# Moving the halo copies of a chunk from behind the next chunk's variance to the end of its own iteration

## The chip, the cores and the metric

The kernel runs on one core of one Trainium2 chip. The metric is device time in microseconds of one execution. The kernel before takes 758.46 us, the median of 3 runs (755.94 to 759.42).

## The reference

The input is `x`, 2048 images of 64 channels, 16 x 16 pixels, float32. The program computes `x + conv(gn(x))`:

```python
g = v.reshape(B_, 32, C_ // 32, H_, W_)         # _gn: groups of 2 channels
((g - mean(g)) / sqrt(var(g) + 1e-5)).reshape(v.shape)
# the convolution, on the normalised image
xp = jnp.pad(x, ((0, 0), (0, 0), (1, 1), (1, 1)))
xp = xp.at[:, :, DST_R, DST_C].set(xp[:, :, SRC_R, SRC_C])    # 30 pixels wrapped
up    = _conv(xp, w_up * UP, b_up)              # 4 x 4, stride 2, 64 -> 64 channels
left  = _conv(xp, w_left * LEFT, b_left)
right = _conv(xp, w_right * RIGHT, b_right)
out[0::2, 0::2], out[1::2, 0::2], out[1::2, 1::2] = up, left, right
x + out * OUT_MASK
```

Each of the three 4 x 4 kernels has 5 non-zero taps, and the mask leaves a hexagon of output pixels.

## The kernel before

**Tiling.** The images go in 64 chunks (`NCHUNK`) of 32. The 128 partitions hold 64 channels of two images, so a chunk is 128 partitions x 16 image pairs (`G`) x 256 pixels. A chunk is loaded into one of 8 slots of `xs`, normalised into one of two buffers `tn` with rows of 18, from which the convolution reads, and the convolution's result is added to the slot in place and stored from it.

**Engines, for chunk k.**

- SyncE issues all transfers: `load(k)` of 2 MB and `store(k)` of 2 MB. A store waits until GpSimd has added all four banks of the chunk (`bank_added`), and the load of chunk k + 7 waits for the store of chunk k - 1, whose slot it takes.
- VectorE computes the statistics: 8 `bn_stats` per chunk over 512 elements each (`bn`, L222), one chunk ahead; then `moments(k)` (L230 to L243), a stream shuffle and small operations on 16 columns that end in `var`; after ScalarE's square root `norms(k)` (L253 to L267), five dependent small operations that end in `nmr`; then `normalise(k)` (L272), 8 of the 16 image pairs. Between the small operations stand `bn_stats` of the chunk ahead. `wrap(k)` (L286) does the 30 wrapped pixels: 5 copies inside `tn`, once both engines have written their pairs (`t_dve`, `t_act`). Its last copy increments `t_ready`, for which the convolution of chunk k waits.
- ScalarE, per iteration k from 2: `root(k)` (L318), the square root; `evacuate(k - 2, ...)` for four banks (L353), 10 activations from PSUM to `res`, each bank after `bank_full`; then `normalise(k, GD)` (L324), the other 8 image pairs.
- TensorE: `convolve(k, ...)`, 240 matmuls in two pairs of banks, each pair behind a small `gate` matmul (L462). Eight banks are two sets of four, one per chunk in turn.
- GpSimd: `add` (L408), 12 additions per chunk, each bank after its evacuation.

**What sets the order.** Each engine runs its own queue in the order written; there is no planner. VectorE's iteration k is `moments(k, k + 1)`, `norms(k, k + 1)`, `normalise(k)`, the last `bn_stats` of chunk k + 1 and a wait for their end. In the kernel before, `wrap(k - 1)` stands inside `moments(k)`, right behind `var` of chunk k. `wrap(0)` stands ahead of the loop and `wrap(63)` behind it. ScalarE's `root(k)` waits for `var` of chunk k and heads the queue of its iteration, so its evacuations and its normalisation start after it.

Of the kernel before, what the change touches and what calls it, by code (L numbers as in the profile page):

```python
# [15 lines left out]
G = 16  # L16
NCHUNK = B // (2 * G)
# [12 lines left out]
def t_at(r, c):  # L30
    return TP * (r - 1) + c
# [33 lines left out]
WRAPS = [  # L65
    (t_at(1, 3), t_at(13, 15), [(13 * TP + 13, -11 * TP - 11, 2), (TP - 1, TP - 1, 4)]),
    (t_at(1, 5), t_at(13, 5), [(13 * TP, -11 * TP, 2), (TP + 2, TP + 2, 4)]),
    (t_at(6, 0), t_at(6, 12), [(13, -11, 2), (2 * TP + 1, 2 * TP + 1, 4)]),
    (t_at(4, 1), t_at(16, 13), [(10 * TP + 5, -14 * TP - 7, 2), (9, -3, 2)]),
    (t_at(7, 13), t_at(7, 1), [(4 * TP + 2, 4 * TP + 2, 2)]),  # L70
]
# [8 lines left out]
def view(tensor, at, dims, first=0, parts=P):  # L80

    full = tensor[:, ]
    row = full.ap[0][0]
    return bass.AP(full.tensor, full.offset + first * row + at, [[row, parts]] + [list(d) for d in dims])


def hex_conv(nc, x, w_up, b_up, w_left, b_left, w_right, b_right, out):
    ctx = ExitStack()
    with ctx:
# [3 lines left out]
        def sem(name):  # L93
            return ctx.enter_context(nc.semaphore(name))
# [38 lines left out]
        bn_done = sem("bn_done")  # L133
# [13 lines left out]
        def t_image(b, g):  # L147
            return view(tn[b], g * T_PAIR + t_at(1, 1), [(TP, HW), (1, HW)])

        def wait_t_free(engine, k):  # L150

            if k < 2:
                engine.wait_ge(cleared, 2)
            else:
                for j in (2, 3):
                    engine.wait_ge(bank_full[j], 2 * (k - 1))

        def x_image(s, g):
            return xs[:, s, g * PIX:(g + 1) * PIX].rearrange("p (r q) -> p r q", q=HW)
# [51 lines left out]
        @block.vector  # L211
        def _(dve):
            def bn(k, u0, u1):

                if k >= NCHUNK:
                    return
                s = k % SLOTS
                if u0 == 0 and k:
                    dve.wait_ge(loaded[s], 16 * (k // SLOTS + 1))
                for u in range(u0, u1):  # L220
                    both = view(xs, (s * G + 2 * u) * PIX, [(1, PIX), (PIX, 2)])
                    last = nc.vector.bn_stats(stats[:, k % 2, 2 * u:2 * u + 2].rearrange("p g a -> p (g a)"), both)  # L222
                if u1 == G // 2:
                    last.then_inc(bn_done, 1)

            def moments(k, ahead):

                done = STAT_OPS * k
                own = stats[:, k % 2]
                nc.vector.stream_shuffle(mate[:].rearrange("p g a -> p (g a)"), own.rearrange("p g a -> p (g a)"),  # L230
                                         [p ^ 1 for p in range(32)]).then_inc(stat_step, 1)
                bn(ahead, 0, 1)
                dve.wait_ge(stat_step, done + 1)
                nc.vector.tensor_tensor(gap[:], own[:, :, 1], mate[:, :, 1], ALU.subtract).then_inc(stat_step, 1)
                nc.vector.tensor_tensor(m2[:], own[:, :, 2], mate[:, :, 2], ALU.add).then_inc(stat_step, 1)  # L235
                nc.vector.tensor_tensor(msum[:], own[:, :, 1], mate[:, :, 1], ALU.add).then_inc(stat_step, 1)  # L236
                dve.wait_ge(stat_step, done + 2)
                nc.vector.scalar_tensor_tensor(gap2[:], gap[:], float(PIX // 2), gap[:],  # L238
                                               op0=ALU.mult, op1=ALU.mult).then_inc(stat_step, 1)
                bn(ahead, 1, 2)  # L240
                dve.wait_ge(stat_step, done + 5)

                nc.vector.scalar_tensor_tensor(var[:], gap2[:], EPS * GROUP, m2[:],  # L243
                                               op0=ALU.add, op1=ALU.add).then_inc(var_ready, 1)
                if k > 1:
                    wrap(k - 1)
                bn(ahead, 2, 3)

            def norms(k, ahead):

                done = STAT_OPS * k + 5
                dve.wait_ge(std_ready, k + 1)
                nc.vector.reciprocal(small[:, 0], std[:]).then_inc(stat_step, 1)  # L253
                bn(ahead, 3, 4)
                dve.wait_ge(stat_step, done + 1)
                nc.vector.scalar_tensor_tensor(small[:, 1], var[:], -0.5 / GROUP, small[:, 0],  # L256
                                               op0=ALU.mult, op1=ALU.mult).then_inc(stat_step, 1)
                bn(ahead, 4, 5)
                dve.wait_ge(stat_step, done + 2)
                nc.vector.tensor_tensor(small[:, 2], small[:, 1], small[:, 0], ALU.mult).then_inc(stat_step, 1)  # L260
                bn(ahead, 5, 6)
                dve.wait_ge(stat_step, done + 3)
                nc.vector.scalar_tensor_tensor(rstd[:], small[:, 2], 1.5, small[:, 0],  # L263
                                               op0=ALU.add, op1=ALU.mult).then_inc(stat_step, 1)
                bn(ahead, 6, 7)
                dve.wait_ge(stat_step, done + 4)
                nc.vector.scalar_tensor_tensor(nmr[:], msum[:], -0.5, rstd[:],  # L267
                                               op0=ALU.mult, op1=ALU.mult).then_inc(norm_ready, 1)

            def t_pairs(b, s, g0, g1):  # L270
                for g in range(g0, g1):
                    last = nc.vector.tensor_scalar(t_image(b, g), x_image(s, g), rstd[:, g:g + 1], nmr[:, g:g + 1],  # L272
                                                   ALU.mult, ALU.add)
                return last

            def normalise(k, pairs=GD):
                dve.wait_ge(norm_ready, k + 1)
                wait_t_free(dve, k)
                t_pairs(k % 2, k % SLOTS, 0, pairs).then_inc(t_dve, 1)

            def wrap(k):
                b = k % 2
                dve.wait_ge(t_dve, k + 1)
                dve.wait_ge(t_act, k + 1)
                for n, (dst, src, dims) in enumerate(WRAPS):
                    last = nc.vector.tensor_copy(view(tn[b], dst, [(T_PAIR, G)] + [(d, n) for d, _, n in dims]),  # L286
                                                 view(tn[b], src, [(T_PAIR, G)] + [(d, n) for _, d, n in dims]))
                last.then_inc(t_ready, 1)


            for n in range(4):
                if n < 3:
                    dve.wait_ge(quarter[n], 16)
                else:
                    dve.wait_ge(loaded[0], 16)
                bn(0, QUARTER // 2 * n, QUARTER // 2 * (n + 1))
            dve.wait_ge(bn_done, 1)
            moments(0, NCHUNK)
            norms(0, NCHUNK)
            normalise(0, GD0)  # L300
            wrap(0)
            bn(1, 0, G // 2)
            dve.wait_ge(bn_done, 2)

            for k in range(1, NCHUNK):
                moments(k, k + 1)
                norms(k, k + 1)
                normalise(k)
                bn(k + 1, 7, G // 2)
                if k + 1 < NCHUNK:  # L310
                    dve.wait_ge(bn_done, k + 2)
            wrap(NCHUNK - 1)

        @block.scalar
        def _(act):
# [194 lines left out]
```

## Time and profile before

| | |
|---|---|
| median of 3 runs | 758.46 us |
| the profiled execution | 755.94 us |
| its span, first to last instruction | 754.2 us |
| TensorE matmuls | 704.0 us busy (93%) |
| VectorE | 680.7 us busy (90%) |
| ScalarE | 580.0 us busy (77%) |
| GpSimd | 393.4 us busy (52%) |
| DMA | 269.68 MB, mean 358 GB/s |
| granted TensorE clock | 0.992 |
| loads and stores of a chunk | 2048 KB each, 17.0 and 17.2 us from issue to landing |

A busy time is the union of an engine's records. Records of neighbouring instructions overlap a little (a copy of 0.17 us is followed by the next one 0.1 us or less later), so that spacing and not duration is what a sequence costs. Matmul ends are modelled. The profiled execution's 755.94 us are the span and 1.7 us around it.

### The profile page before, as it was taken

What the parts mean: (1) busy time and instruction counts of PE and PEld (TensorE: products, weight loads), DVE (VectorE), ACT (ScalarE), POOL (GpSimd) and SP (SyncE); (2) the same over time, 40 slices, a digit from 0 to 9 for tenths busy, and PEclk for the clock granted to TensorE, in tenths of its full rate; (3) what the DMA queues carried; (4) which work ended last, traced back from release to release, by engine and by line L of the source; (5) the groups of instructions that cost most, each with busy time, mean ns of one, the idle gap of its engine ahead of it and who ended that gap; (6) DMA issues with size and microseconds to landing.
All of it is one profiled execution on the core that took longest, in us unless ns stands there. A gap on an engine that the chain in (4) does not pass through costs nothing.

```text
span 754.2 us, 36563 instructions
## 1 busy us (share of the span) xinstructions
PE 704.0 (93%) x15762; PEld 635.6 (84%) x15762; DVE 680.7 (90%) x2113; ACT 580.0 (77%) x1258; POOL 393.4 (52%) x795
## 2 busy tenths in 40 slices
PE   0999999999999999999999999999999999999983
PEld 0889998989899989898888888888888888888883
DVE  5899999999999999999989999999999999999930
ACT  3598888888888888878777787787787787787863
POOL 1066556655565556546456455455455455465563
PEclk9999999999999999999999999999999999999996
DMA  9999999999999999999999999999999999999984
GB/s 266 341 363 377 378 381 377 372 359 375 356 369 375 357 370 362 363 362 357 369 360 367 364 376 370 363 377 365 375 376 361 371 367 371 364 369 373 360 282 164
DMA packets 265022, 269.68 MB, mean 358 GB/s; under 512 B 2640, under 2 KB 264784, under 8 KB 264976
## 3 DMA queue, kind: packets, MB, share of 16 engines
q1 hardware_dynamic: 264976, 269.23, 104.7%
q14 instruction: 37, 0.30, 0.1%
q8 instruction: 9, 0.15, 0.1%
HBM read 135.01 MB, written 134.22 MB: 357 GB/s over the span
## 4 chain that ended last, share of the span: by engine, by line
DMA 51%; DVE 36%; PE 5%; issue 4%; POOL 2%; ACT 1%; SPq 1%; POOLq 0%; ACTq 0%; DVEq 0%
DMA xs<-in_x 29%; DMA out<-xs 20%; DVE stats L222 15%; DVE tn L272 11%; PE bank L450 5%; DVE tn L286 3%; POOL xs L408 2%; DVE nmr L267 1%; DMA xs<-in_L_conv_w_right 1%; DVE rstd L263 1%; DVE mate L230 1%; DVE small L256 1%; DVE var L243 1%; DVE small L253 1%; ACT res L353 0%
## 5 line engine op out<-in xcount | busy, mean ns | idle before, releaser
L450 PE MATMUL bank<-tn,wts 64*64 64x192 f32 (+6 forms) x15600 | 689.5, 322 | 5.8 <-issue 5.8
L450 PEld LDWEIGHTS bank<-tn,wts 64*64 64x64 f32 x15600 | 616.2, 137 | 38.8 <-issue 5.4
L408 POOL TENSOR_TENSOR xs<-res,xs 128x192 f32<-128x192 f32 (+6 forms) x780 | 390.6, 536 | 355.3 <-ACT res L353 355.1
L222 DVE BATCH_NORM_STATS2 stats<-xs 128x6 f32<-128x512 f32 x512 | 353.5, 693 | 32.8 <-DMA xs<-in_x 32.8
L353 ACT ACTIVATE res<-bank,bias 64x512 f32<-64x512 f32 (+6 forms) x650 | 304.7, 469 | 51.3 <-PE bank L450 42.0
L324 ACT ACTIVATE tn<-xs,nmr,rstd 128x256 f32<-128x256 f32 x511 | 258.9, 592 | 4.8 <-DVE nmr L267 3.3
L272 DVE TENSOR_SCALAR tn<-xs,rstd,nmr 128x256 f32<-128x256 f32 x513 | 199.5, 459 | 2.3
L318 ACT ACTIVATE std<-var 128x16 f32<-128x16 f32 x64 | 13.8, 216 | 108.2 <-DVE var L243 108.2
L286 DVE COPY tn<-tn 128x128 f32<-128x128 f32 (+2 forms) x320 | 57.3, 256 | 6.3 <-ACT tn L324 6.0
L462 PEld LDWEIGHTS bank<-blank 128*128 128x128 f16 x130 | 12.5, 96 | 52.6 <-ACT res L353 27.7
L462 PE MATMUL bank<-blank 128*128 128x2 f16 x130 | 23.0, 177 | 18.7 <-ACT res L353 17.2
L263 DVE SCALAR_TENSOR_TENSOR rstd<-small 128x16 f32<-128x16 f32 x64 | 27.7, 432 | 0.1
L267 DVE SCALAR_TENSOR_TENSOR nmr<-msum,rstd 128x16 f32<-128x16 f32 x64 | 25.1, 392 | 0.1
L429 PE MATMUL bank<-ident,xs 64*128 64x64 f32 x32 | 7.1, 419 | 17.2 <-ACT xs L366 17.2
L429 PEld LDWEIGHTS bank<-ident,xs 64*128 64x128 f32 x32 | 6.9, 329 | 17.2 <-ACT xs L366 17.2
L256 DVE SCALAR_TENSOR_TENSOR small<-var,small 128x16 f32<-128x16 f32 x64 | 19.9, 311 | 0.1
L253 DVE RECIPROCAL small<-std 128x16 f32<-128x16 f32 x64 | 15.3, 238 | 0.3 <-ACT std L318 0.3
L230 DVE STREAM_SHUFFLE mate<-stats 128x48 f32<-128x48 f32 x64 | 13.2, 206 | 0.0
L235 DVE TENSOR_TENSOR m<-stats,mate 128x16 f32<-128x16 f32 x64 | 11.2, 175 | 0.0
L236 DVE TENSOR_TENSOR msum<-stats,mate 128x16 f32<-128x16 f32 x64 | 11.1, 174 | 0.0
L238 DVE SCALAR_TENSOR_TENSOR gap<-gap 128x16 f32<-128x16 f32 x64 | 10.8, 169 | 0.0
L260 DVE TENSOR_TENSOR small<-small 128x16 f32<-128x16 f32 x64 | 10.6, 166 | 0.1
(18 smaller groups left out, 33.8 us busy)
## 6 DMA issues: line engine op xcount, KB each, us to landing
xs<-in_x SPq DMA_DIRECT2D x63, 2048.0 KB, 17.0
out<-xs SPq DMA_DIRECT2D x63, 2048.0 KB, 17.2
xs<-in_x SPq DMA_DIRECT2D x4, 512.0 KB, 5.4
out<-xs SPq DMA_DIRECT2D x2, 1024.0 KB, 4.5
xs<-in_L_conv_w_up SPq DMA_DIRECT2D x1, 256.0 KB, 8.2
xs<-in_L_conv_w_left SPq DMA_DIRECT2D x1, 256.0 KB, 8.9
xs<-in_L_conv_w_right SPq DMA_DIRECT2D x1, 256.0 KB, 10.0
bias<-in_L_conv_b_up SPq DMA_DIRECT2D x2, 0.2 KB, 8.9
```

Source lines behind the costliest of these rows:

```text
L222: last = nc.vector.bn_stats(stats[:, k % 2, 2 * u:2 * u + 2].rearrange("p g a -> p (g a)"), both)
L253: nc.vector.reciprocal(small[:, 0], std[:]).then_inc(stat_step, 1)
L256: nc.vector.scalar_tensor_tensor(small[:, 1], var[:], -0.5 / GROUP, small[:, 0], op0=ALU.mult, op1=ALU.mult).then_inc(stat_step, 1)
L263: nc.vector.scalar_tensor_tensor(rstd[:], small[:, 2], 1.5, small[:, 0], op0=ALU.add, op1=ALU.mult).then_inc(stat_step, 1)
L267: nc.vector.scalar_tensor_tensor(nmr[:], msum[:], -0.5, rstd[:], op0=ALU.mult, op1=ALU.mult).then_inc(norm_ready, 1)
L272: last = nc.vector.tensor_scalar(t_image(b, g), x_image(s, g), rstd[:, g:g + 1], nmr[:, g:g + 1], ALU.mult, ALU.add)
L286: last = nc.vector.tensor_copy(view(tn[b], dst, [(T_PAIR, G)] + [(d, n) for d, _, n in dims]), view(tn[b], src, [(T_PAIR, G)] + [(d, n) fo ...
L324: last = nc.scalar.activation(t_image(k % 2, g), x_image(k % SLOTS, g), ACT.Identity, bias=nmr[:, g:g + 1], scale=rstd[:, g:g + 1])
L353: last = nc.scalar.activation(res[onto, BANK_AT[j] + at:BANK_AT[j] + at + cols], psum[NB * b + j][banks, at:at + cols], ACT.Identity, bias ...
L408: last = nc.gpsimd.tensor_tensor(onto, view(res, at, [(rows * w, pairs), (w, rows), (1, w)]), onto, ALU.add)
L450: last = nc.tensor.matmul(psum[bank + j][to:to + C, at:at + cols], wts[first:first + C, NT * rect[0] + n, :], taps(b, rect, tap, g0, pairs ...
L462: nc.tensor.matmul(psum[j][:, BANK_COLS[j % NB]:BANK_COLS[j % NB] + 2], blank[:], blank[:, 0:2], start=True, stop=True, skip_group_check=True)
```

## The change

`wrap(k)` leaves `moments(k + 1)` and stands at the end of iteration k, behind `normalise(k)` and the remaining `bn_stats` of chunk k + 1. The wait for these `bn_stats`, which stood at the end of the iteration, goes into `wrap` ahead of its last copy. The `bn_stats` units are dealt out anew: two instead of one (units 2 and 3) follow `var`, units 4 and 5 stand in `norms`, where four stood, and two (6 and 7) instead of one follow `normalise`. The last two small operations of `norms` have no `bn_stats` ahead of them any more. The other engines' programs are the same.

```diff
--- before.py
+++ after.py
@@ -242,27 +242,23 @@
 
                 nc.vector.scalar_tensor_tensor(var[:], gap2[:], EPS * GROUP, m2[:],
                                                op0=ALU.add, op1=ALU.add).then_inc(var_ready, 1)
-                if k > 1:
-                    wrap(k - 1)
-                bn(ahead, 2, 3)
+                bn(ahead, 2, 4)
 
             def norms(k, ahead):
 
                 done = STAT_OPS * k + 5
                 dve.wait_ge(std_ready, k + 1)
                 nc.vector.reciprocal(small[:, 0], std[:]).then_inc(stat_step, 1)
-                bn(ahead, 3, 4)
+                bn(ahead, 4, 5)
                 dve.wait_ge(stat_step, done + 1)
                 nc.vector.scalar_tensor_tensor(small[:, 1], var[:], -0.5 / GROUP, small[:, 0],
                                                op0=ALU.mult, op1=ALU.mult).then_inc(stat_step, 1)
-                bn(ahead, 4, 5)
+                bn(ahead, 5, 6)
                 dve.wait_ge(stat_step, done + 2)
                 nc.vector.tensor_tensor(small[:, 2], small[:, 1], small[:, 0], ALU.mult).then_inc(stat_step, 1)
-                bn(ahead, 5, 6)
                 dve.wait_ge(stat_step, done + 3)
                 nc.vector.scalar_tensor_tensor(rstd[:], small[:, 2], 1.5, small[:, 0],
                                                op0=ALU.add, op1=ALU.mult).then_inc(stat_step, 1)
-                bn(ahead, 6, 7)
                 dve.wait_ge(stat_step, done + 4)
                 nc.vector.scalar_tensor_tensor(nmr[:], msum[:], -0.5, rstd[:],
                                                op0=ALU.mult, op1=ALU.mult).then_inc(norm_ready, 1)
@@ -278,11 +274,14 @@
                 wait_t_free(dve, k)
                 t_pairs(k % 2, k % SLOTS, 0, pairs).then_inc(t_dve, 1)
 
-            def wrap(k):
+            def wrap(k, ahead):
                 b = k % 2
                 dve.wait_ge(t_dve, k + 1)
                 dve.wait_ge(t_act, k + 1)
                 for n, (dst, src, dims) in enumerate(WRAPS):
+                    if n == len(WRAPS) - 1 and ahead < NCHUNK:
+
+                        dve.wait_ge(bn_done, ahead + 1)
                     last = nc.vector.tensor_copy(view(tn[b], dst, [(T_PAIR, G)] + [(d, n) for d, _, n in dims]),
                                                  view(tn[b], src, [(T_PAIR, G)] + [(d, n) for _, d, n in dims]))
                 last.then_inc(t_ready, 1)
@@ -298,7 +297,7 @@
             moments(0, NCHUNK)
             norms(0, NCHUNK)
             normalise(0, GD0)
-            wrap(0)
+            wrap(0, NCHUNK)
             bn(1, 0, G // 2)
             dve.wait_ge(bn_done, 2)
 
@@ -306,10 +305,8 @@
                 moments(k, k + 1)
                 norms(k, k + 1)
                 normalise(k)
-                bn(k + 1, 7, G // 2)
-                if k + 1 < NCHUNK:
-                    dve.wait_ge(bn_done, k + 2)
-            wrap(NCHUNK - 1)
+                bn(k + 1, 6, G // 2)
+                wrap(k, k + 1)
 
         @block.scalar
         def _(act):
```

## Rows read from the trace of the kernel before

**Rows 1.** Busy time in two stretches; columns: stretch, length, engines, PEclk, DMA share, GB/s.

```profile
36.83:304.39 267.56, 266.40 (x5949) 240.20 (x5948) 265.37 (x826) 222.50 (x475) 153.16 (x300) 1.00 1.07 369
304.39:703.91 399.52, 382.75 (x8579) 345.46 (x8572) 370.22 (x1156) 311.30 (x665) 211.74 (x420) 1.00 1.07 368
```

**Rows 2.** The waits from 300 to 700 us: total, times, longest.

```profile
DVE stats L222 <- DMA xs<-in_x: 25.9, 34, 1.4
```

**Rows 3.** Timeline, one period: start, duration, engine, line, operation, count, [idle before, releaser].

```profile
408.36 0.15 DVE L243 SCALAR_TENSOR_TENSOR var<-gap,m 128x16 f32<-128x16 f32 x1
408.44 0.85 DVE L286 COPY tn<-tn 128x128 f32<-128x128 f32 x5
408.55 0.22 ACT L318 ACTIVATE std<-var 128x16 f32<-128x16 f32 x1 [2.50 <-DVE var L243]
408.67 4.87 ACT L353 ACTIVATE res<-bank,bias 128x480 f32<-128x480 f32 x10
...
409.39 6.03 POOL L408 TENSOR_TENSOR xs<-res,xs 128x288 f32<-128x288 f32 x12 [5.54 <-ACT res L353]
...
409.41 0.17 PE L462 MATMUL bank<-blank 128*128 128x2 f16 x1 [0.73 <-ACT res L353]
...
409.81 0.23 DVE L253 RECIPROCAL small<-std 128x16 f32<-128x16 f32 x1
...
413.05 0.39 DVE L267 SCALAR_TENSOR_TENSOR nmr<-msum,rstd 128x16 f32<-128x16 f32 x1
413.47 3.06 DVE L272 TENSOR_SCALAR tn<-xs,rstd,nmr 128x256 f32<-128x256 f32 x8
413.56 4.05 ACT L324 ACTIVATE tn<-xs,nmr,rstd 128x256 f32<-128x256 f32 x8
...
418.07 0.71 DVE L222 BATCH_NORM_STATS2 stats<-xs 128x6 f32<-128x512 f32 x1 [0.67 <-DMA xs<-in_x]
...
419.67 0.15 DVE L243 SCALAR_TENSOR_TENSOR var<-gap,m 128x16 f32<-128x16 f32 x1
```

**Rows 4.** Timeline of VectorE in an earlier period, without a wait for a load.

```profile
162.65 0.21 DVE L230 STREAM_SHUFFLE mate<-stats 128x48 f32<-128x48 f32 x1
...
164.34 0.15 DVE L243 SCALAR_TENSOR_TENSOR var<-gap,m 128x16 f32<-128x16 f32 x1
```

**Rows 5.** Timeline of the start.

```profile
17.10 3.55 ACT L324 ACTIVATE tn<-xs,nmr,rstd 128x256 f32<-128x256 f32 x7
...
20.74 0.85 DVE L286 COPY tn<-tn 128x128 f32<-128x128 f32 x5 [3.98 <-ACT tn L324]
21.52 4.89 DVE L222 BATCH_NORM_STATS2 stats<-xs 128x6 f32<-128x512 f32 x8
...
28.13 0.16 DVE L243 SCALAR_TENSOR_TENSOR var<-gap,m 128x16 f32<-128x16 f32 x1
...
31.61 0.16 DVE L267 SCALAR_TENSOR_TENSOR nmr<-msum,rstd 128x16 f32<-128x16 f32 x1
```

**Rows 6.** Timeline, the variance of chunk 2.

```profile
36.83 0.15 DVE L243 SCALAR_TENSOR_TENSOR var<-gap,m 128x16 f32<-128x16 f32 x1
```

**Rows 7.** Timeline of the last iteration.

```profile
712.76 0.21 DVE L230 STREAM_SHUFFLE mate<-stats 128x48 f32<-128x48 f32 x1
...
713.48 0.17 DVE L243 SCALAR_TENSOR_TENSOR var<-gap,m 128x16 f32<-128x16 f32 x1
...
716.01 0.59 DVE L263 SCALAR_TENSOR_TENSOR rstd<-small 128x16 f32<-128x16 f32 x1
...
717.21 3.65 DVE L272 TENSOR_SCALAR tn<-xs,rstd,nmr 128x256 f32<-128x256 f32 x8
...
722.88 2.62 DVE L286 COPY tn<-tn 128x128 f32<-128x128 f32 x5 [2.02 <-ACT tn L324]
723.40 3.08 POOL L408 TENSOR_TENSOR xs<-res,xs 128x288 f32<-128x288 f32 x5 [2.69 <-ACT res L353]
...
726.66 3.00 PE L450 MATMUL bank<-tn,wts 64*64 64x144 f32 x98
```

## The prediction

> **What bounds the kernel now.** I read the page first: matmuls 93% busy, VectorE 90%, ScalarE 77%, GpSimd 52%, and a DMA row that is full in nearly every slice. Three engines near their limit say little of one, so I went to busy time by stretch, cut where the variance of a chunk starts: 36.83 is chunk 2, 304.39 chunk 27, 703.91 chunk 62 [rows 1, 6]. From 2 to 27 are 25 periods in 267.56 us, 10.70 us each; TensorE is busy for 266.40 of them, so this stretch is TensorE's. From 27 to 62 are 35 periods in 399.52 us, 11.41 us each, with TensorE idle for 17 us. A chunk moves 2 x 2.097 MB, and at the 368 GB/s of that row it takes 11.40 us: this stretch goes at the pace of the loads, the first one having lived on chunks loaded ahead. The waits agree: `bn_stats` waited for loads 34 times from 300 to 700 us, 25.9 us in all [rows 2].
>
> Then I read one period of the timeline [rows 3]. `var` starts at 408.36, the five copies of `wrap(k-1)` at 408.44, and the TensorE gate follows the copies' end at 409.41. It is put down to ScalarE, but the copies end at 409.29, and `t_ready` is the wait that ends last. ScalarE: root at 408.55, ten evacuations from 408.67 to 413.54, eight normalisations from 413.56 to 417.61, then nothing until its next root (such a pause was 2.50 us before the root at 408.55). The point to see is that `var` of the next chunk does not wait for these normalisations: the copies that need them stand behind it.
>
> **The change, in steps.** The number of copies (5), of `bn_stats` (8) and of small operations per chunk stays. What changes is the order on VectorE, and with it a loop: `var(k+1)` now stands behind `wrap(k)`, which waits for ScalarE's `normalise(k)`, which stands behind four evacuations and the root, which wait for `var(k)`. No part of this loop can overlap another. Its length from `var(k)` to `var(k+1)`:
>
> - `var` start to root start: 0.19 (408.36 to 408.55) [rows 3].
> - root start to the first normalisation: 5.01 (408.55 to 413.56) [rows 3]. The evacuations ran without a wait there, and will: the convolution whose banks they empty is released some 14 us earlier (two periods less the 10.2 at which `t_ready` comes after its `var`) and takes 10.7. In this row `nmr` ended at 413.44, so it held nothing up.
> - eight normalisations: 4.05 [rows 3].
> - their end to the first copy: 0.09 (17.10 + 3.55 to 20.74), the one place at the start where VectorE waits just so [rows 5].
> - the copies to the shuffle of the next `moments`: 0.78 if it follows like the next `bn_stats` at 21.52 [rows 5], 0.85 plus some 0.04 if it waits for the last copy's end. I take 0.85, and nothing for the wait for the `bn_stats` that moved into `wrap`: they are long done.
> - shuffle to `var`, no load waited for: 1.69 (162.65 to 164.34) [rows 4].
>
> Sum 11.88 us; with the ends of the unknown joints 11.75 to 12.0.
>
> The other branch into `wrap(k)` is VectorE's own. In the row, `var` to the reciprocal is 1.45, with the copies (0.78) and one `bn_stats`; now it is two `bn_stats`, whose spacing is (4.89 - 0.71)/7 = 0.60 [rows 3, 5]: 1.27. Reciprocal to the end of `nmr` was 3.63 with four `bn_stats` between [rows 3], now two: 2.43, plus some 0.1 for results no longer covered (two joints). Normalising then starts at 3.9, which helps nobody, since ScalarE is at its evacuations until 5.2. The eight images take 3.06 [rows 3] to 3.65, the row where all of them lie beside GpSimd's additions [rows 7]; two `bn_stats` add 1.3. So VectorE is at `wrap` 8.2 to 8.8 us after `var`, ScalarE at 9.35: ScalarE ends last, with 0.5 to 1.1 us to spare. With `rstd` at 0.59 instead of 0.44 and `nmr` as much dearer [rows 7] some 0.3 more goes, still cover.
>
> Queued behind the waiting copy are the shuffle, the `bn_stats` of chunk k+2 and `var(k+1)`; for that waits ScalarE's whole queue, and behind it GpSimd's additions, and the stores. The loop of 11.88 is longer than TensorE's 10.70 and the loads' 11.41, so it becomes the pace everywhere. The waits for loads should vanish.
>
> The convolution is released 10.2 us after its own `var` (9.35 + 0.85) where it was 11.41 + 0.93, 2 us earlier; but in a steady loop that shifts TensorE's phase and not the period, so it is worth something at the end only. There `wrap(63)` starts 9.4 us after `var(63)` as now and is done at 12.0 (722.88 + 2.62 - 713.48), but TensorE, which kept the last convolution waiting until 13.2 (726.66), will be done with chunk 62 by then: about -1.0 [rows 7].
>
> The start: `var(1)` at 28.13 is untouched [rows 5]. `wrap(1)` used to stand behind `var(2)`. `nmr` of chunk 1 ended at 31.77 and moves ahead of two `bn_stats` less 0.1 for each bared joint, and behind one more: about 0.5 earlier. Eight normalisations later it is 35.5, then the copies and `moments`: 35.5 + 0.85 + 1.69 = 38.0 for `var(2)`, +1.2 against 36.83 [rows 5, 6].
>
> The sum against the profiled span of 754.2: start +1.2; 25 periods at 11.88 - 10.70 make +29.5; 35 at 11.88 - 11.41 make +16.4; the last period (chunk 62 to 63, nothing ahead to take statistics of) was 9.57 (703.91 to 713.48) and becomes 11.88 less the 0.97 by which shuffle to `var` is shorter there (0.72 against 1.69), +1.3 [rows 1, 4, 7]; the end -1.0. Together +47.4: a span of 801.6, and with the 1.7 around it 803. The profiled execution is the fastest of the three runs, and the median is 0.3% above it; that spread belongs to a kernel paced by transfers, and one paced by its engines should sit close to the profiled sum, so I add nothing.
>
> The trace shows a price that the copies would pay in the wrong place: beside GpSimd's additions (723.40) the five took 2.62 us, against 0.85 elsewhere [rows 3, 7]. In an ordinary period GpSimd ends 7.1 us after `var` (409.39 + 6.03 - 408.36), and the moved copies start at 9.3, so I charge 0.85. The Trainium skill ("GPSIMD Engine Reference", Specifications) says that GpSimd's SBUF interfaces are shared with VectorE and contended by two-port instructions; by that rule the trace agrees, and it speaks against the change only if the additions should drift later.
>
> **Rivals.**
>
> A. *The pace stays where it is; no loss.* The load wait and TensorE's limit set the end as now, and the earlier release of the convolution closes TensorE's pause of 0.5 to 0.7 us before the gate. For it: in the load-paced stretch each period has 2.5 us in which ScalarE idles [rows 3]. Against it: the loop would have to be under 10.70 us, 1.2 less than its rows add up to; at exactly 11.41 only the later stretch is saved and the kernel still takes 1.2 + 25 x 0.71 + 1.3 - 1.0 more, some 775. Time of A: 756 less 1.0, 755. The Trainium skill ("Perfetto Trace Analysis", Optimization Strategy) would have one find the gaps on the busiest engine and make what they wait for start sooner; that is what the change does for TensorE, and it names the same outcome as A.
>
> B. *VectorE reaches the copies last.* Every small operation at the dearer figures, the normalising at 3.65 and the bared joints at 0.2 each would bring it to 9.5 to 9.7; the loop becomes 12.1 to 12.2, +0.3 over 61 periods, about 820.
>
> C. *The copies run beside the additions.* If evacuations or additions slip by over 2.2 us, each period pays 2.62 - 0.85 = 1.77: loop 13.65, some 910. Nothing in the rows moves them so.
>
> **How the numbers follow.** Forecast 0.81, A 0.06 (which I split: 0.04 no change, 0.02 faster), a loop shortened by joints I have counted twice, near 775 to 790, 0.05, B 0.07, C 0.01. The forecast's own ends are 11.75 and 12.0 over 61 periods: 795 and 811. The range reaches from 792 to 818. What can be told from no change is 0.5%, 4 us: faster 0.02, same 0.04, slower 0.94.
>
> **What would show it.** The period from `var` to `var` should be the same, near 11.9, at 100 us and at 600 us. VectorE's main wait should be the first copy's for ScalarE's normalisations, 0.5 to 1.1 us 62 times, and its waits for loads nearly gone; GB/s should fall to about 353 (4.194 MB per 11.88 us) and be flat; TensorE should pause over 1 us per period. ScalarE should wait for `var` about 2.7 us per period (11.88 less 9.2), in the early stretch too. If the copies last 0.85 at 9.35 us after `var` but the period is not 11.9, the joints are wrong. If there are still waits for loads at 11.4 us per period, A is right. If the granted clock falls from 1.00 in the longer pauses of TensorE, the convolutions lengthen and the sum is too small.

## The result, and the profile after

The changed kernel takes 799.62 us (median of 4 runs, 798.47 to 800.12) against 758.18 us (755.94 to 759.42) for the kernel before: ratio 1.0547, 95% interval 1.0521 to 1.0575. The forecast was 803.

The chain that ended last, from the page of the changed kernel, by engine and by line:

```profile
ACT 63%; DVE 22%; issue 10%; PE 2%; DMA 2%; SPq 0%; DVEq 0%; ACTq 0%; POOL 0%; POOLq 0%
ACT tn L321 32%; ACT res L350 30%; DVE stats L222 10%; DVE tn L285 6%; PE bank L447 2%; DVE mate L230 2%; DMA xs<-in_L_conv_w_right 2%; DVE m L235 1%; DVE msum L236 1%; DVE var L243 1%; DVE gap L238 1%; DVE gap L234 1%; ACT xs L363 0%; ACTq L341 0%; SPq L177 0%
```

Before, transfers were half of this chain:

```profile
DMA 51%; DVE 36%; PE 5%; issue 4%; POOL 2%; ACT 1%; SPq 1%; POOLq 0%; ACTq 0%; DVEq 0%
```

Now they are 2% of it, and ScalarE, an engine 73% busy over the span, is 63%: its normalisations (L321) and its evacuations (L350) alternate with VectorE's statistics and copies. On the page, then, the limit is neither the busiest engine nor the memory; that it is a round trip between two engines is read from the timeline below and tested by the experiments.

One period, timeline of the changed kernel (start, duration, engine, line, operation, count, [idle before, releaser]):

```profile
103.71 3.45 DVE L268 TENSOR_SCALAR tn<-xs,rstd,nmr 128x256 f32<-128x256 f32 x8
...
104.70 4.05 ACT L321 ACTIVATE tn<-xs,nmr,rstd 128x256 f32<-128x256 f32 x8
...
107.09 1.30 DVE L222 BATCH_NORM_STATS2 stats<-xs 128x6 f32<-128x512 f32 x2
...
108.86 0.86 DVE L285 COPY tn<-tn 128x128 f32<-128x128 f32 x5 [0.47 <-ACT tn L321]
...
109.63 0.20 DVE L230 STREAM_SHUFFLE mate<-stats 128x48 f32<-128x48 f32 x1
...
109.85 0.17 PE L459 MATMUL bank<-blank 128*128 128x2 f16 x1 [1.00 <-DVE tn L285]
...
111.32 0.16 DVE L243 SCALAR_TENSOR_TENSOR var<-gap,m 128x16 f32<-128x16 f32 x1
...
111.52 0.22 ACT L315 ACTIVATE std<-var 128x16 f32<-128x16 f32 x1 [2.76 <-DVE var L243]
111.64 4.86 ACT L350 ACTIVATE res<-bank,bias 128x480 f32<-128x480 f32 x10
...
115.06 0.43 DVE L263 SCALAR_TENSOR_TENSOR nmr<-msum,rstd 128x16 f32<-128x16 f32 x1
115.53 3.46 DVE L268 TENSOR_SCALAR tn<-xs,rstd,nmr 128x256 f32<-128x256 f32 x8
...
116.53 4.05 ACT L321 ACTIVATE tn<-xs,nmr,rstd 128x256 f32<-128x256 f32 x8
```

Set beside [rows 3], three lines tell it. The copies (L285) begin at 108.86, after an idle of 0.47 us that ScalarE ended: its eight normalisations from 104.70 end at 108.75. `var` of the next chunk begins only at 111.32, behind the copies. And the root at 111.52 starts the five microseconds after which ScalarE can normalise again (116.53). From 104.70 to 116.53 is one period: 11.83 us.

The waits of the changed kernel (total, times, longest):

```profile
PE bank L459 <- DVE tn L285: 58.5, 60, 1.8
DVE tn L285 <- ACT tn L321: 35.4, 64, 3.6
...
DVE stats L222 <- DMA xs<-in_x: 8.7, 4, 4.3
```

The waits for loads, 34 from 300 to 700 us alone before [rows 2], are four in the whole execution, all of them for the quarters of the first chunk. VectorE now waits for ScalarE at the copies in all 64 chunks, and TensorE at its gate for the copies in 60, about 0.97 us each. ScalarE waits 2.76 us for `var` in the period shown; 2.7 was forecast.

Busy time from 300 to 700 us in the changed kernel, columns as in [rows 1]:

```profile
300.00:700.00 400.00, 367.97 (x8217) 332.49 (x8209) 380.25 (x1111) 302.06 (x646) 208.99 (x408) 1.00 1.07 355
```

TensorE is busy for 92.0% of the stretch (95.8% in the later one before [rows 1]), the rate is 355 GB/s for 368, and the granted clock is 1.00, the 2.4 GHz level, in spite of the longer pauses.

Where the time went, from the starts of `var` in both traces:

| | before | changed | difference | forecast |
|---|---|---|---|---|
| to `var` of chunk 1 | 28.13 | 30.26 | +2.13 | 0 |
| chunk 1 to 2 | 8.70 | 9.92 | +1.22 | +1.2 |
| chunk 2 to 62, 60 periods | 667.08 | 709.37 | +42.29 | +45.9 |
| chunk 62 to 63 | 9.57 | 10.86 | +1.29 | +1.3 |
| from there to the end | 40.72 | 38.19 | -2.53 | -1.0 |
| span | 754.2 | 798.6 | +44.4 | +47.4 |

### The profile page after: what moved, and what is told of

Read it like the earlier page. It is cut to its first block, busy times and chain, and to the rows that moved or that the text cites. A ratio compares the mean times of both kernels' runs of the same rounds, so it can differ in the third digit from the quotient of the medians.

```text
span 798.6 us, 36563 instructions
## 1 busy us (share of the span) xinstructions
PE 707.6 (89%) x15762; PEld 638.7 (80%) x15762; DVE 720.5 (90%) x2113; ACT 579.3 (73%) x1258; POOL 397.6 (50%) x795
## 4 chain that ended last, share of the span: by engine, by line
ACT 63%; DVE 22%; issue 10%; PE 2%; DMA 2%; SPq 0%; DVEq 0%; ACTq 0%; POOL 0%; POOLq 0%
ACT tn L321 32%; ACT res L350 30%; DVE stats L222 10%; DVE tn L285 6%; PE bank L447 2%; DVE mate L230 2%; DMA xs<-in_L_conv_w_right 2%; DVE m L235 1%; DVE msum L236 1%; DVE var L243 1%; DVE gap L238 1%; DVE gap L234 1%; ACT xs L363 0%; ACTq L341 0%; SPq L177 0%
## 5 line engine op out<-in xcount | busy, mean ns | idle before, releaser
L405 POOL TENSOR_TENSOR xs<-res,xs 128x192 f32<-128x192 f32 (+6 forms) x780 | 394.8, 542 | 395.5 <-ACT res L350 395.2
L222 DVE BATCH_NORM_STATS2 stats<-xs 128x6 f32<-128x512 f32 x512 | 341.7, 691 | 8.7 <-DMA xs<-in_x 8.7
L350 ACT ACTIVATE res<-bank,bias 64x512 f32<-64x512 f32 (+6 forms) x650 | 304.1, 468 | 20.3 <-PE bank L447 10.6
L321 ACT ACTIVATE tn<-xs,nmr,rstd 128x256 f32<-128x256 f32 x511 | 258.9, 591 | 4.5 <-DVE nmr L263 2.9
L268 DVE TENSOR_SCALAR tn<-xs,rstd,nmr 128x256 f32<-128x256 f32 x513 | 221.0, 501 | 2.3
L285 DVE COPY tn<-tn 128x128 f32<-128x128 f32 (+2 forms) x320 | 56.6, 253 | 35.5 <-ACT tn L321 35.4
L260 DVE SCALAR_TENSOR_TENSOR rstd<-small 128x16 f32<-128x16 f32 x64 | 30.9, 482 | 2.2
L254 DVE SCALAR_TENSOR_TENSOR small<-var,small 128x16 f32<-128x16 f32 x64 | 28.9, 452 | 0.1
L263 DVE SCALAR_TENSOR_TENSOR nmr<-msum,rstd 128x16 f32<-128x16 f32 x64 | 26.9, 420 | 2.2
L238 DVE SCALAR_TENSOR_TENSOR gap<-gap 128x16 f32<-128x16 f32 x64 | 10.8, 169 | 0.0
L234 DVE TENSOR_TENSOR gap<-stats,mate 128x16 f32<-128x16 f32 x64 | 10.5, 164 | 0.1
## 6 DMA issues: line engine op xcount, KB each, us to landing
xs<-in_L_conv_w_right SPq DMA_DIRECT2D x1, 256.0 KB, 12.1
```

The lines of the kernel that those rows point to most:

```text
L321: last = nc.scalar.activation(t_image(k % 2, g), x_image(k % SLOTS, g), ACT.Identity, bias=nmr[:, g:g + 1], scale=rstd[:, g:g + 1])
L350: last = nc.scalar.activation(res[onto, BANK_AT[j] + at:BANK_AT[j] + at + cols], psum[NB * b + j][banks, at:at + cols], ACT.Identity, bias ...
L405: last = nc.gpsimd.tensor_tensor(onto, view(res, at, [(rows * w, pairs), (w, rows), (1, w)]), onto, ALU.add)
```

## The experiments

The theory was the one of the forecast, called L: a loop from `var` through root, evacuations and normalisations of ScalarE to the copies and back to `var`. "Period" is the mean from `var` of chunk 2 to `var` of chunk 62 in the profiled execution; it is 11.12 for the kernel before (10.70 and then 11.41) and 11.82 for the changed one. L with a number behind it is a line of each kernel's own text, so the same operation stands a few lines apart.

### Both edits, one at a time

`undo_move`, against the changed kernel:

```diff
                 nc.vector.scalar_tensor_tensor(var[:], ...).then_inc(var_ready, 1)
+                if k > 1:
+                    wrap(k - 1, NCHUNK)
                 bn(ahead, 2, 4)
...
                 bn(k + 1, 6, G // 2)
-                wrap(k, k + 1)
+                if k + 1 < NCHUNK:
+                    dve.wait_ge(bn_done, k + 2)
+            wrap(NCHUNK - 1, NCHUNK)
```

> The changed kernel with its copies alone put back behind the variance of the next chunk; the new dealing out of the bn_stats (two behind the variance, two in norms, two behind normalise) stays. Theory L (a loop through ScalarE: the copies wait for its normalisations and stand ahead of the next variance): the whole loss goes, 756 to 760 us, period 10.7 early and 11.4 late. Rival J (the bared joints between the small operations and the dearer copies beside GpSimd cost it): most of the loss stays, 780 or more.

Measured: 758.91 us, ratio to before 1.0035 (1.0018 to 1.0052). Putting the copies back takes away 40.7 us of the changed kernel's 799.62. Some 0.35% above the kernel before is left.

`move_only`, against the kernel before:

```diff
-                if k > 1:
-                    wrap(k - 1)
...
+                    if n == len(WRAPS) - 1 and ahead < NCHUNK:
+                        dve.wait_ge(bn_done, ahead + 1)
...
                 bn(k + 1, 7, G // 2)
-                if k + 1 < NCHUNK:
-                    dve.wait_ge(bn_done, k + 2)
-            wrap(NCHUNK - 1)
+                wrap(k, k + 1)
```

> The kernel before with the copies alone moved to the end of the iteration (their last one behind the wait for bn_stats), the bn_stats dealt out as before. Theory L: the same loop of 11.82 us, since nmr comes 4.3 us after var and ScalarE is at its evacuations until 5.2; 798 to 802 us. Rival J: clearly less than the changed kernel's 799.6, as no joint is bared, by some 0.2 us a period, 787 or so.

Measured: 800.90 us, ratio 1.0575 (1.0542 to 1.0607), period 11.83. The place of the copies alone makes the whole loss, and the new dealing out of the `bn_stats` adds nothing to it. A period of `move_only`:

```profile
602.99 0.49 DVE L265 SCALAR_TENSOR_TENSOR nmr<-msum,rstd 128x16 f32<-128x16 f32 x1
...
603.52 3.16 DVE L270 TENSOR_SCALAR tn<-xs,rstd,nmr 128x256 f32<-128x256 f32 x8
603.96 4.05 ACT L322 ACTIVATE tn<-xs,nmr,rstd 128x256 f32<-128x256 f32 x8
...
608.11 0.86 DVE L286 COPY tn<-tn 128x128 f32<-128x128 f32 x5 [0.81 <-ACT tn L322]
...
610.58 0.15 DVE L243 SCALAR_TENSOR_TENSOR var<-gap,m 128x16 f32<-128x16 f32 x1
```

`nmr` comes later here than in the changed kernel (its end is 0.48 us before ScalarE's first normalisation, against 1.04 there), and the copies still begin 0.1 us after ScalarE's end. VectorE waits 0.81 us for it. The rival J, that the bared joints cause the loss, falls with both runs. (A joint is the step between two small operations of which the second needs the first; it is bared when no `bn_stats` stands in it.)

But `undo_move` has a surprise in it. Its period is 11.13 us from the first to the last chunk, where the kernel before had 10.70 and then 11.41. Busy time from 300 to 700 us, and a piece of its timeline:

```profile
300.00:700.00 400.00, 390.10 (x8708) 352.04 (x8704) 394.70 (x1188) 319.63 (x683) 215.93 (x432) 1.00 1.07 369
```

```profile
611.39 0.49 DVE L260 TENSOR_TENSOR small<-small 128x16 f32<-128x16 f32 x1
611.91 0.54 DVE L262 SCALAR_TENSOR_TENSOR rstd<-small 128x16 f32<-128x16 f32 x1
612.48 0.32 DVE L265 SCALAR_TENSOR_TENSOR nmr<-msum,rstd 128x16 f32<-128x16 f32 x1
```

VectorE hardly ever waits. The product at L260 takes 0.49 us beside GpSimd's additions, and the two operations behind it follow one by one with nothing between. In the kernel before, `bn_stats` filled these two joints and L260 took 0.15; in the changed kernel the same product (L258) takes 0.15 too:

```profile
604.48 0.15 DVE L260 TENSOR_TENSOR small<-small 128x16 f32<-128x16 f32 x1
```

```profile
114.35 0.15 DVE L258 TENSOR_TENSOR small<-small 128x16 f32<-128x16 f32 x1
```

A `bn_stats` stands right ahead of the product in all three kernels, so its 0.34 us more are no bared joint. From start to start, averaged over the periods between chunks 5 and 27 of each trace, the product costs 0.51 us for 0.09 in the kernel before, and `rstd` and `nmr` behind the two bared joints cost 0.93 together for 0.80; the eight normalisations give 0.13 back. So the new dealing out costs VectorE about 0.4 us a period in this kernel (11.13 against 10.70, the early pace that VectorE of the kernel before kept up with), but only 0.1 of it lies in the bared joints. Why the product is dearer in this place beside the additions was not tried. None of this shows in the time. Whether the transfers hide it is asked below.

### A dose on either side

`act_plus` gives ScalarE one more normalisation per chunk, `dve_plus` gives VectorE one more `bn_stats`; both write to a spare tile:

```diff
             def normalise(k, g0):
...
+                if k >= LAG:
+                    nc.scalar.activation(view(spare, 0, [(HW, HW), (1, HW)]), x_image(k % SLOTS, G - 1), ...)
                 for g in range(g0, G):
```

```diff
                 normalise(k)
+                if k + 1 < NCHUNK:
+                    nc.vector.bn_stats(spare[:], view(xs, ((k + 1) % SLOTS * G) * PIX, [(1, PIX), (PIX, 2)]))
                 bn(k + 1, 6, G // 2)
```

> The changed kernel with one more normalisation per chunk on ScalarE from chunk 2 on (pair 15 once more, into a spare tile), nothing else. Theory L: ScalarE's branch is the one that ends last, so the period grows by the whole spacing of 0.51 us, to 12.33; 61 or 62 periods make +31: 829 to 833 us. Rival V (VectorE's own work sets the period, its waits being cover): VectorE waits 0.47 us at the copies now and would only wait longer, but a rival that has VectorE, the loads or TensorE as the bound gives 800, no change.

> The changed kernel with one more bn_stats per chunk on VectorE, between normalise and the copies (over the next chunk's first unit, into a spare tile). Theory L: it fills the 0.47 us that VectorE waits there, and only the rest of its spacing of 0.60 to 0.62 us shows: +0.13 to +0.15 a period, +8 to +9: 807 to 810 us. Rival V (VectorE's own work sets the period): the whole 0.6, +37: 836 us.

Measured: `act_plus` 830.44 us (1.0975, 1.0939 to 1.1011), period 12.33, which is the whole 0.51. `dve_plus` 801.37 us (1.0591, 1.0556 to 1.0626), period 11.85: of 0.61 us of new work 0.03 shows. The same VectorE stretch in `dve_plus`:

```profile
601.36 3.46 DVE L269 TENSOR_SCALAR tn<-xs,rstd,nmr 128x256 f32<-128x256 f32 x8
604.75 0.69 DVE L310 BATCH_NORM_STATS2 spare<-xs 128x6 f32<-128x512 f32 x1
605.37 1.29 DVE L223 BATCH_NORM_STATS2 stats<-xs 128x6 f32<-128x512 f32 x2
606.58 0.83 DVE L286 COPY tn<-tn 128x128 f32<-128x128 f32 x5
...
607.34 0.19 DVE L231 STREAM_SHUFFLE mate<-stats 128x48 f32<-128x48 f32 x1
```

There is no idle before the copies any more; they follow the last `bn_stats` at its ordinary spacing. This calibrates VectorE: its own work comes to 11.85 - 0.61 = 11.24 us a period in the changed kernel, 0.58 less than the loop (0.61 being the spacing of one `bn_stats`). I had expected +0.13 to +0.15, taking the 0.47 us idle of the timeline for all the room there is. The copies had also lost their overlap of 0.08 with the record before them, so the idle time read from this timeline understated the room, by 0.11 in all.

### Shortening ScalarE's branch

`gd9` moves one image pair from ScalarE to VectorE (`GD = 9` for 8).

> The changed kernel with 9 image pairs normalised on VectorE and 7 on ScalarE (GD = 9 for 8). Theory L with the sizes now known: ScalarE's branch loses a spacing of 0.51 us and would allow 11.31; VectorE's own work, 11.24 us a period (11.85 with the extra bn_stats less its 0.61), gains a normalisation of 0.43 and asks for 11.67. The later of the two rules: 11.67, -0.15 a period, 789 to 792 us. A rival in which only ScalarE's branch counts: -0.51 a period, 769 us; one in which only VectorE's counts: +0.43, 825 us.

Measured: 785.38 us (1.0378, 1.0356 to 1.0400), period 11.57. The later of two branches rules, as expected, and neither single branch fits. The size is 0.10 a period off: nine normalisations on VectorE take 3.79 us, eight took 3.46, so the ninth costs 0.33 and not 0.43, and 11.24 + 0.33 is 11.57:

```profile
600.17 3.79 DVE L268 TENSOR_SCALAR tn<-xs,rstd,nmr 128x256 f32<-128x256 f32 x9
```

`act_split` leaves VectorE as it is and changes the order on ScalarE:

```diff
                 root(k)
-                for j in range(NB):
+                for j in range(NB - 1):
                     evacuate(k - LAG, k % 2, j)
                 normalise(k, GD)
+                evacuate(k - LAG, k % 2, NB - 1)
```

> The changed kernel with ScalarE's last bank of evacuations (6 of its 10 activations, 2.16 us) moved behind its normalisations; VectorE's queue is the changed one. Theory L: the normalisations start when nmr is there, 4.26 us after var for 5.2, and end at 8.3, ahead of VectorE's own arrival at the copies; ScalarE drops out of the loop, the period is VectorE's 11.24, 60 x -0.58 = -35: 763 to 767 us. Rival P (the copies at the end of the iteration cost in themselves, by keeping the next chunk's variance and so everything behind it late): no such gain, 795 or more.

Measured: 760.16 us, ratio 1.0050 (1.0033 to 1.0067), period 11.16. With the copies still at the end of the iteration, 39.5 us are gone. That is 3 us below the range. Up to 2 of them are not the kernel's, as the kernel before took 756.09 beside it, where it took 758.18 beside the changed one. The rest goes with VectorE's own work: the eight normalisations take 3.16 here for 3.46, where GpSimd's first additions end in the midst of them and the last bank's come later, and the first 25 periods, which have no wait for a load, take 11.04 each for 11.24. Its waits and the end of a period:

```profile
ACT tn L321 <- DVE nmr L263: 76.1, 62, 2.9
...
DVE stats L222 <- DMA xs<-in_x: 13.9, 16, 4.5
...
DVE tn L285 <- ACT tn L321: 3.9, 3, 3.4
```

```profile
601.48 4.05 ACT L321 ACTIVATE tn<-xs,nmr,rstd 128x256 f32<-128x256 f32 x8 [1.20 <-DVE nmr L263]
...
605.56 2.16 ACT L350 ACTIVATE res<-bank,bias 64x176 f32<-64x176 f32 x6
605.79 0.84 DVE L285 COPY tn<-tn 128x128 f32<-128x128 f32 x5
...
607.38 0.71 DVE L222 BATCH_NORM_STATS2 stats<-xs 128x6 f32<-128x512 f32 x1 [0.62 <-DMA xs<-in_x]
607.79 1.49 POOL L406 TENSOR_TENSOR xs<-res,xs 128x112 f32<-128x112 f32 x4 [4.92 <-ACT res L350]
```

ScalarE now waits for `nmr` in 62 chunks, ends its normalisations at 605.53, 0.26 us before VectorE comes to the copies, and evacuates the last bank beside them. VectorE waits for ScalarE three times in the whole execution and for loads 16 times, four of them for the first chunk. This is the strongest evidence for L: VectorE's program was not changed.

`combo` went further, with `act_split`, `GD = 7` and one `bn_stats` moved from between `var` and `nmr` to behind `normalise`:

> As act_split, and besides 9 pairs on ScalarE and 7 on VectorE (GD = 7), one bn_stats fewer between var and nmr and one more behind normalise. Theory L: nmr comes at 3.56 after var, ScalarE's nine normalisations end at 8.2, ScalarE's branch asks for 10.8 and VectorE's work for 10.8 (11.24 less 0.43). Then the loads rule again, whose mean over the whole run of the kernel before was 11.12 a period: 754 to 759 us, level with the kernel before. If the last bank's additions, which now run on GpSimd beside the small operations behind the shuffle, make these dearer: up to 11.3, 766 us.

Measured: 761.73 us (1.0071, 1.0054 to 1.0088), period 11.14. This is a miss: the time is some 3 us above the range of 754 to 759, though under the 766 of the alternative, and 5.6 above the 756.09 that the kernel before took beside it. The term that failed is VectorE's own work, put at 10.8 us a period. The first 25 periods have no wait for a load and take 11.06 each: the seven normalisations give back the 0.42 us that they should, but `nmr` costs 0.12 more, and `var` and the first product a little more. The mean of 11.14 only looks like the pace of the kernel before, whose first 25 periods took 10.70. The rest of the difference in the profiled executions lies at the start: `var` of chunk 1 comes at 31.8 us for 28.1, and the loop has its first turn there as in the changed kernel (+1.1). The additions of the last bank do make operations behind the shuffle dearer, so that part of the alternative holds:

```profile
607.28 1.42 POOL L406 TENSOR_TENSOR xs<-res,xs 128x112 f32<-128x112 f32 x4 [4.88 <-ACT res L350]
607.75 0.30 DVE L243 SCALAR_TENSOR_TENSOR var<-gap,m 128x16 f32<-128x16 f32 x1
```

`var`, 0.16 us elsewhere, takes 0.30 beside them. No version that does all the work beats the kernel before.

### Are the loads the floor that hides the rest?

Three kernels store half of the pairs of chunks 0 to 62 and leave the other half of the output out: the kernel before, `undo_move` and the changed one.

```diff
-                sp.dma_start(out_dram[k], xs[:, s, :].rearrange("p (g q) -> p g q", g=G)).then_inc(stored[s], 16)
+                sp.dma_start(out_dram[k][:, :G // 2],
+                             xs[:, s, :].rearrange("p (g q) -> p g q", g=G)[:, :G // 2]).then_inc(stored[s], 16)
```

> The kernel before, storing only half of the image pairs of chunks 0 to 62 (the other half of the output is left out), so a chunk moves 3.1 MB for 4.2. If the loads' pace is what holds its later stretch at 11.4 us a period, this stretch falls to TensorE's 10.7, 35 periods x -0.69 = -24: 732 to 735 us. If the later stretch is held by something else: 756, no change.

> The kernel with the copies put back behind the variance and the new dealing out of the bn_stats, with the same half stores. If its even 11.13 us a period is VectorE's own work (never idle, two bared joints and the rest beside GpSimd) and only happens to match the mean pace of the transfers: no change, 756 to 760 us. If it is the transfers': 735 or so, as the kernel before with half stores.

> The changed kernel with the same half stores. Theory L: the loop of 11.82 us has no transfer in it, so nothing changes: 797 to 801 us, perhaps 1 or 2 less where the first loads land sooner. A theory in which the transfers share in the loss: under 790.

Measured: 737.75 us (0.9733, 0.9717 to 0.9750), 757.71 us (0.9995, 0.9982 to 1.0007) and 798.76 us (1.0532, 1.0514 to 1.0550), with periods of 10.75, 11.14 and 11.84. Busy time from 300 to 700 us, first of the kernel before with half stores, then of the changed one:

```profile
300.00:700.00 400.00, 400.00 (x8984) 361.36 (x8978) 395.87 (x1221) 329.14 (x704) 228.59 (x447) 1.00 0.89 275
```

```profile
300.00:700.00 400.00, 367.71 (x8217) 330.81 (x8207) 380.29 (x1110) 302.41 (x646) 209.31 (x408) 1.00 0.86 266
```

With fewer bytes to move the kernel before drops to TensorE's pace and its matmuls fill all 400 us. VectorE is nearly as full (395.87 of 400 here, and 265.37 of 267.56 in the early stretch of [rows 1]), which the forecast did not say; TensorE is named for the chain that ended last in this kernel:

```profile
PE 93%; DVE 2%; DMA 2%; issue 1%; ACT 1%; SPq 0%; POOL 0%; POOLq 0%; DVEq 0%
```

The changed kernel moves 266 GB/s for 355 and does not get faster: no transfer has a part in the loop. And `half_undo` keeps its 11.14, so that this is VectorE's own work. It costs nothing in the full kernel only because the kernel before, with the 11.41 of its transfers in the later stretch, takes 11.12 a period on the mean as well. Where the transfers do not hold it back it costs 20 us (757.71 against 737.75). `half_before` came out 3 to 6 us above its range: its `var` of chunk 1 was at 31.7 us, and the last 35 periods take 10.78, where I had taken 10.70 (the first 25 take 10.71).

## Why the prediction came out as it did

**The mechanism.** The forecast named the loop, its six terms and which branch ends last. The copies' place alone makes the loss (`undo_move`, `move_only`), ScalarE's work adds to the period in full and VectorE's does not (`act_plus`, `dve_plus`), and cutting ScalarE's branch ends it (`act_split`).

**The terms of the loop,** read in the changed kernel's period: `var` to root 0.20 (forecast 0.19), root to normalisations 5.01 (5.01), normalisations 4.05 (4.05), to the copies 0.11 (0.09), copies to shuffle 0.77 (0.85), shuffle to `var` 1.69 (1.69): 11.83 for 11.88. The term mis-sized is the copies to the shuffle. I had two candidates, 0.78 and 0.89, and went between them; the shuffle follows the copies like any other instruction, and the cheap end was right. Times 60 that is 4.8 us, of which the other terms give back about 1: the 60 periods came out 3.6 us below the forecast. The forecast span is 3.0 us above the measured one, and not 5, by luck, since the start added 2.1 us that no term foresaw. For the spread between runs I added nothing: the profiled execution took 800.35 us, and the four of the median lie up to 1.9 below it.

**VectorE's branch.** Forecast at 8.2 to 8.8 us after `var`, with 0.5 to 1.1 us to spare. Measured: it came at 8.9, 0.1 beyond (the `bn_stats` from 107.09 end at 108.39, `var` was at 99.50, one period before 111.32), and the room is 0.58 us by the dose, at the lower edge of the forecast; the wait of 0.47 that the timeline shows is just below it. The normalisations take 3.46, near the dear end of 3.06 to 3.65, since nearly all of them now lie beside GpSimd's additions. The cover held: rival B was 0.6 us away.

**The start.** The loop's first turn is +1.22 as forecast. The 2.13 us ahead of it are the landing of the first chunk's quarters, for which VectorE waited 8.7 us in all. The programs are the same up to there, and the kernel before with half stores has its `var` of chunk 1 at 31.7. Over the twelve profiled executions of this document it lies between 28.1 and 32.2, with that of the kernel before the earliest. So it is a spread between executions and not part of the change, and I had no term for it.

**The end.** Forecast -1.0, measured -2.5. The part forecast is there: the last convolution starts 12.1 us after `var` of chunk 63, for 13.2 [rows 7]. The rest goes with pauses of TensorE that the profile puts down to "issue": in the last 25 us of the kernel before they were four, 5.3 us in all, and here two:

```profile
785.90 3.69 PE L447 MATMUL bank<-tn,wts 64*64 64x56 f32 x128 [2.51 <-issue]
...
789.90 0.26 PE L447 MATMUL bank<-tn,wts 64*64 64x64 f32 x1 [0.31 <-issue]
```

Why they differ was not tried, and stays open.

**Rival A** (no loss, the loads keep the pace) did not occur. The gap that it wanted closed opened instead: TensorE's pause before the gate is 0.97 us now, where I had written over 1. The reading in the Trainium skill ("Perfetto Trace Analysis", Optimization Strategy), to find the gaps of the busiest engine and make what they wait for start sooner, led to A; here what TensorE waits for does start sooner within its iteration, and the iterations come further apart, because moving it put a second wait into the queue that starts the next one.

**Rival C** (the copies beside the additions) did not occur in any ordinary period: GpSimd ended at 106.69, the copies began at 108.86. It holds in the last one as before, where the copies took 2.58 us beside additions:

```profile
769.79 2.58 DVE L285 COPY tn<-tn 128x128 f32<-128x128 f32 x5 [2.69 <-ACT tn L321]
```

By the Trainium skill ("GPSIMD Engine Reference", Specifications) GpSimd and VectorE share their SBUF interfaces; the traces agree, with 0.86 us against 2.58 for the same five copies.

**The edit that ScalarE's branch covers.** The two bared joints and the `bn_stats` dealt out anew cost no time here. I put 0.1 us on the joints, and in `undo_move` they cost about that. Dearer small operations I had named only as a loss of cover and under rival B; in `undo_move` one of them, the product, costs VectorE 0.4 us a period.

## What to carry to other kernels

Before moving an instruction with a wait in an in-order queue, list what stands behind it that starts the engine it waits for: if the chain comes back to the wait, add up the loop, and compare it with the pace of every other bound; its length can be had to 0.5% from the timeline of the kernel before. Here the wait cost nothing behind `var`, the instruction that keeps the other engine supplied, and 5.5% of the time ahead of it. Where such a loop has to be, look first at the part that stands between request and answer, which may hold work that can stand outside: moving six evacuations of ScalarE behind the answer was worth 39 us here, with no work removed.

## What the runs showed of the hardware

Idle time in the timeline ahead of a waiting VectorE instruction (0.47 us) was 0.11 us less than the work that could be put there for nothing (0.58 us), and the overlap of 0.08 between neighbouring records is most of that. Small VectorE operations of 16 columns took 0.15 to 0.18 us away from GpSimd's additions and mostly 0.3 to 0.6 beside them, while `bn_stats` stayed at 0.70 in both. A `bn_stats` right ahead did not settle it: the product behind one took 0.15 us beside additions in the changed kernel and 0.49 in `undo_move`. TensorE kept a granted clock of 1.00 with a pause of 1 us in each period of 11.82.
